# Layer 0 of a two-layer kernel: one order for all batches against an order written out for each batch and engine

### What is the reference?

```
x = x + xattn(layernorm(x), ctx, ...)                 # scores 512x64 a batch, softmax, values
y = layernorm(x); xln = ln1(y)
att = (sigmoid(xln @ Wr) * (xln @ Wv)) @ Wo; state = xln @ Ws
h = ln2(y + att)
bids = conf * capital * difficulty + h @ W_aff;  winner = argmax(bids)     # of 3
hr = square(relu(h @ K[e]));  out[e] = hr @ V[e]      # e = 0, 1
out[2] = (h @ W1) * sigmoid(state @ W2) @ W3
x = x + y + att + out[winner] * scale
```

### Which lines change?

Every engine's list of layer 0 is written out from the first to the last piece, each in an order of its own, and the order differs from batch to batch. `front`, `batch`, `tile` and `Fori` go. The waits on PSUM that stood in PE's pieces stand in PE's list now. In the steady part tile t runs beside the front of batch t+4 and later, and `turn_x1` of a batch comes before `trans_down` of the batch ahead of it. `scores` becomes `scores_first` and `scores_last`, with the bias as one matmul of 256 columns (`cs` is stored four times over); `bid_scores` becomes `bids_first` and `bids_last`. The full squares of chunks 1, 4 and 6 are a DVE product. The iotas and DVE's four tables move into the setup.

```diff
-            ms, vs, cs = sb("ms", [P, KC, S]), sb("vs", [P, C]), sb("cs", [1, S])
+            ms, vs, cs = sb("ms", [P, KC, S]), sb("vs", [P, C]), sb("cs", [1, NT * S])
...
+            ON_DVE = (1, 4, 6)
...
-                    def scores(b):
+                    def score(t):
+                        dst = pa[:, t * S:(t + 1) * S]
+                        for c in range(KC):
+                            m = pe.matmul(dst, fm_a[:, c, t * P:(t + 1) * P], ms[:, c, :], start=False, stop=(c == KC - 1), skip_group_check=True)
+                        return m
+
+                    def scores_first(b):
                         pe.wait_ge(fm0_done, b + 1)
                         pe.wait_ge(small_loaded, 64 * b + 64)
-                        for t in range(NT):
-                            dst = pa[:, t * S:(t + 1) * S]
-                            for c in range(KC):
-                                pe.matmul(dst, fm_a[:, c, t * P:(t + 1) * P], ms[:, c, :], start=(c == 0), stop=False)
-                            m = pe.matmul(dst, ones[:, :], cs[:, :], start=False, stop=True)
+                        pe.matmul(pa[:, 0:NT * S], ones[:, :], cs[:, :], start=True, stop=False, skip_group_check=True)
+                        for t in range(NT // 2):
+                            score(t)
+
+                    def scores_last(b):
+                        for t in range(NT // 2, NT):
+                            m = score(t)
                         m.then_inc(scores_done, 1)
...
+                    def square(c):
+                        def piece(t):
+                            v.wait_ge(relu_done, HC * t + c + 1)
+                            after(v, rlo_done, HC * t + c - 1)
+                            v.tensor_tensor(hr_sq[:, c % 2, :], hr_r[:, c % 2, :], hr_r[:, c % 2, :], ALU.mult).then_inc(rsq_dve, 1)
+                        return piece
```

More of the change, by code:

```diff
@@ L970, in _ @@
+                    square(7)(16)
+                    normal_text(16)
                 @block.tensor
@@ new lines, in _ @@
+                    mixed(0)
+                    both(0)
+                    stats2(0)
+                    attended(1)
+                    normal2(0)
+                    stats1(1)
+                    stats0(2)
+                    norms1(1)
+                    h_low(0)
+                    shift0(2)
+                    bids(0)
+                    gate_up(0)(0)
+                    gate_up(1)(0)
+                    gate_low(0)(0)
+                    gate_low(1)(0)
+                    shift(2)
@@ new lines, in _ @@
+                    low(hi1_done, lo1_done)(1)
+                    total(2)
+                    evacuate(0)
+                    slots_(0)
+                    gated(1)
+                    low(hi2_done, lo2_done)(1)
+                    mixed(1)
+                    stats2(1)
+                    both(1)
+                    attended(2)
+                    normal2(1)
+                    stats1(2)
+                    stats0(3)
+                    h_low(1)
+                    norms1(2)
+                    shift0(3)
@@ new lines, in _ @@
+                    mixed(4)
+                    stats2(4)
+                    both(4)
+                    square_low(3)(1)
+                    normal2(4)
+                    attended(5)
+                    square(4)(1)
+                    stats1(5)
+                    square_low(4)(1)
+                    stats0(6)
+                    norms1(5)
+                    t_low(2)
+                    shift0(6)
+                    h_low(4)
+                    square_low(5)(1)
+                    bids(4)
@@ new lines, in _ @@
+                    slots_(4)
+                    square_low(2)(2)
+                    gated(5)
+                    collect(1)
+                    low(hi2_done, lo2_done)(5)
+                    stats3(1)
+                    mixed(5)
+                    shift3(1)
+                    both(5)
+                    stats2(5)
+                    attended(6)
+                    normal2(5)
+                    square_low(3)(2)
+                    square(4)(2)
+                    stats1(6)
+                    stats0(7)
@@ new lines, in _ @@
+                    square_low(2)(3)
+                    both(6)
+                    stats2(6)
+                    attended(7)
+                    normal2(6)
+                    square(4)(3)
+                    square_low(3)(3)
+                    stats1(7)
+                    stats0(8)
+                    norms1(7)
+                    h_low(6)
+                    shift0(8)
+                    square_low(4)(3)
+                    bids(6)
+                    square_low(5)(3)
+                    gate_up(0)(6)
@@ new lines, in _ @@
+                    square(1)(4)
+                    total(8)
+                    square_low(1)(4)
+                    gated(7)
+                    largest(3)
+                    low(hi2_done, lo2_done)(7)
+                    square_low(2)(4)
+                    mixed(7)
+                    both(7)
+                    stats2(7)
+                    square_low(3)(4)
+                    attended(8)
+                    normal2(7)
+                    square(4)(4)
+                    stats1(8)
@@ new lines, in _ @@
+                    square_low(2)(5)
+                    stats2(8)
+                    both(8)
+                    square_low(3)(5)
+                    normal2(8)
+                    attended(9)
+                    square(4)(5)
+                    stats1(9)
+                    square_low(4)(5)
+                    stats0(10)
+                    norms1(9)
+                    square_low(5)(5)
+                    h_low(8)
+                    shift0(10)
+                    square(6)(5)
@@ new lines, in _ @@
+                    mixed(10)
+                    square_low(2)(7)
+                    stats2(10)
+                    both(10)
+                    square_low(3)(7)
+                    attended(11)
+                    normal2(10)
+                    square(4)(7)
+                    stats1(11)
+                    stats0(12)
+                    norms1(11)
+                    h_low(10)
+                    shift0(12)
+                    square_low(4)(7)
+                    square_low(5)(7)
@@ new lines, in _ @@
+                    square_low(1)(9)
+                    mixed(12)
+                    square_low(2)(9)
+                    stats2(12)
+                    both(12)
+                    square_low(3)(9)
+                    attended(13)
+                    normal2(12)
+                    square(4)(9)
+                    stats1(13)
+                    stats0(14)
+                    norms1(13)
+                    square_low(4)(9)
+                    h_low(12)
+                    shift0(14)
```

2563 lines of the change are left out of this document (2362 added, 201 removed).

### What did one profiled run look like?

How to read it: one execution, slowest core, us unless ns; L and a number is a source line. 1 busy time by engine, 2 the same in 40 slices (tenths; PEclk the granted TensorE clock), 3 DMA queues, 4 the chain that set the end, 5 groups by cost and what they waited for, 6 DMA issues and landing times. The chain is left out here.

```text
span 1807.8 us, 27211 instructions
## 1 busy us (share of the span) xinstructions
PE 1471.5 (81%) x8399; PEld 1147.0 (63%) x8441; DVE 1144.7 (63%) x2967; ACT 975.0 (54%) x1484; POOL 344.8 (19%) x311
## 2 busy tenths in 40 slices
PE   5734667999899999999999987771886977999996
PEld 1223556788778777787877876661554325787875
DVE  4643444567566756676667653331788986888985
ACT  2212214555665566455655564452895815878783
POOL 1100101110122012210221011005540012343430
PEclk9656677989899989998999999895898989999998
DMA  6840102433444334433543345653220001111111
GB/s 178 286 118 17 40 12 87 135 125 114 145 152 139 123 124 157 144 133 115 167 133 128 122 140 176 196 178 122 79 78 8 0 15 33 59 59 58 58 59 36
DMA packets 115172, 192.01 MB, mean 106 GB/s; under 512 B 18033, under 2 KB 84145, under 8 KB 115058
## 3 DMA queue, kind: packets, MB, share of 16 engines
q1 hardware_dynamic: 96256, 145.64, 25.7%
q0 software_dynamic: 13664, 43.28, 6.8%
q10 hardware_dynamic: 5170, 2.10, 0.6%
HBM read 134.08 MB, written 57.97 MB: 106 GB/s over the span
## 5 line engine op out<-in xcount | busy, mean ns | idle before, releaser
L899 ACT ACTIVATE hr_r<-pair 128x512 f32<-128x512 f32 x136 | 79.9, 588 | 159.5 <-PE pair L158 159.1
L156 PE MATMUL pair<-kv_ring,hr_lo 128*128 128x256 f32 x544 | 158.5, 291 | 3.9 <-DVE acc_s L1364 3.9
L157 PE MATMUL pair<-kv_ring,hr_hi 128*128 128x256 f32 x544 | 155.1, 285 | 0.0
L158 PE MATMUL pair<-kv_ring,hr_hi 128*128 128x256 f32 x544 | 155.0, 285 | 0.0
L1955 POOL DMA_INDIRECT ff<-x_scratch,slots x64 | 89.0, 1391 | 241.5 <-POOLq L1434 140.5
L156 PE MATMUL pair<-th_hi,kv_ring 128*128 128x512 f32 x272 | 114.4, 420 | 24.1 <-issue 15.6
L1357 DVE TENSOR_TENSOR hr_lo<-hr_sq,hr_hi 128x512 fp32r<-128x512 f32 x136 | 94.0, 692 | 53.1 <-ACT hr_sq L913 25.6
L1975 ACT ACTIVATE ff<-pair,hbs,s1h 128x512 f32<-128x512 f32 x128 | 95.5, 773 | 55.5 <-PE pair L2045 50.0
L762 POOL TENSOR_TENSOR rs<-var,neg_half 128x8 f32<-128x8 f32 x16 | 32.1, 2003 | 441.1 <-DVE var L1213 441.1
L156 PEld LDWEIGHTS pair<-kv_ring,hr_lo 128*128 128x128 f32 x544 | 105.8, 195 | 12.7 <-issue 9.4
L157 PE MATMUL pair<-th_lo,kv_ring 128*128 128x512 f32 x272 | 108.4, 399 | 0.0
(11 more groups left out here) (389 smaller groups left out, 4334.0 us busy)
## 6 DMA issues: line engine op xcount, KB each, us to landing
kv_ring<-expert_scratch SPq DMA_DIRECT2D x136, 512.0 KB, 3.7
acc_s<-rows_scratch SPq DMA_DIRECT2D x17, 528.0 KB, 5.2
xn_s<-rows_scratch SPq DMA_DIRECT2D x17, 512.0 KB, 3.9
x_scratch<-acc_s SPq DMA_DIRECT2D x17, 512.0 KB, 5.2
text_scratch<-text SPq DMA_DIRECT2D x17, 512.0 KB, 3.9
expert_scratch<-expert_space POOLq DMA_DIRECT2D x2, 4096.0 KB, 21.2
x_in<-in_x SPq DMA_DIRECT2D x16, 512.0 KB
out<-ff SPq DMA_DIRECT2D x16, 512.0 KB, 2.9
```

The source lines that it names most:

```text
L156: pe.matmul(dst, st[1], mv[0], start=start, stop=False, skip_group_check=True)
L157: pe.matmul(dst, st[0], mv[1], start=False, stop=False, skip_group_check=True)
L158: return pe.matmul(dst, st[0], mv[0], start=False, stop=stop, skip_group_check=True)
L899: s.activation(hr_r[:, c % 2, :], up_ps[:, (c % 2) * T:(c % 2 + 1) * T], ACT.Relu).then_inc(relu_done, 1)
```

### How fast was the old version?

| | |
|---|---|
| Median of 3 runs | 1795.3 us (1792.99 to 1796.29) |
| Profiled execution | 1809.51 us |
| its span, first to last instruction | 1807.8 us |
| mean granted clock of TensorE | 0.891 |
| PE busy | 1471.5 us (81%) |
| PE weight loads busy | 1147.0 us (63%) |
| DVE busy | 1144.7 us (63%) |
| ACT busy | 975.0 us (54%) |
| POOL busy | 344.8 us (19%) |

### What did the forecast say?

PE was taken to bound layer 0; gains of 4 start, 17 ramp, 13 scores, 50 clock, 34 waits and 4 tail, together 122 us off the 1795.3 median, gave 1673, stated as 1672, with a range of 1610 to 1765.

### What happened to the run time?

Faster: a run takes 5.3% less time than it did.

The changed kernel takes 1701.6 us (median of 4, 1699.6 to 1705.4) beside 1795.8 for the kernel before in the same rounds; the ratio is 0.947 (0.944 to 0.951). A second set of runs gave 1696.4 and 0.942 (0.940 to 0.945). The forecast of 1672 had the direction and most of the mechanism; it promised 123 us where 94 to 106 came. The first time lies just past the likeliest case's own range of 1640 to 1700, the second just within it.

The account below looks back on a forecast made before the run.

Parts of the forecast that it names:

- the likeliest case: The forecast of 1672 us for the whole kernel, own range 1640 to 1700, chance 0.50.
- Start: Iotas leave the loop's head: 5.5 us gained, or 3.3 if GpSimd's 8 us return before pow; 4 taken.
- Ramp: Before up(0) of tile 0, fronts run inside the previous batch's middle: 162 us against 171, gain 17.
- Scores: Four 1x64 bias matmuls become one 1x256 of 0.43 us: 1.0 saved per batch, 13 us for 13 batches.
- Clock: Splitting the unbroken bids and scores on PE mostly stops the half-clock falls: 50 of 67 us back, bounds 0 and 60.
- PE's waits: Four regular waits (act_lo, row, probs_t, xn), 51.7 us, get covered by other PE work: 34 gained, bounds 0 and 52.
- The late gate: DVE's gate, barely covered between value and output: 1.5 us left in each of twelve batches for it and its like, 18.
- Tail: Tiles running alone at layer 0's end: 4 gained of 25.9 us idle, bounds -10 and 15.
- Squares: Three of eight squares go from ACT to DVE, where PE pieces already cover them: 0 gained.
- unrolling: Writing out the loop's iterations: 0, within 1 us for each of nine.
- the clock still falls: Rival: PE's clock still falls once per batch, so the 50 us come back: 1722 us, chance 0.17.
- the chain of a batch: Slower rival: a batch's chain, not PE, sets the period; at 61.5 us per batch, 1815 us, chance 0.08.

Follow-up runs that it names:

- the six places: The changed kernel with room for six expert chunks in place of four, each asked for two pieces earlier: 1669.9 us, ratio 0.927.
- SP's order: The changed kernel with six expert-chunk places, and SP asking for chunks 4 and 5 directly behind chunk 3: 1656.5 us, ratio 0.921.
- two remedies: Kernel before with trans_up(0) between bid scores and scores: 1766.4 us; with only the scores' bias merged: 1766.6 us; both plus iotas: 1738.0 us.

### Why the prediction came out 29 us low

The profiled execution of before had some 14 us that no other had: its part behind layer 0 took 590 us, against 574 to 578 in the changed kernel and in the experiments. Taking the gains off the median was right for that reason.

*Start*: 4 forecast, 3.7 in the trace and 0.5 to 5 by itself. The smaller gain holds: GpSimd's stand is met again, 7.93 us before pow, which starts at 119.62 where 119.96 was worked out. That the stand is a load is argued, for the profile names no cause ("issue"). The Trainium skill (GPSIMD Engine Reference, Instruction dispatch) has some 6 us for the first call of a freshly loaded kernel; that the stand moves to the next instruction agrees with it, and the measured size is 8.

*Ramp*: 161.9 us against 162 forecast, with turns 46 to 48 us apart behind the first. Right.

*Scores*: the term was too small. The 1x256 costs 0.62 and not 0.43, but the eight matmuls of 64 columns became cheaper as well, which I had not considered: 1.34 per batch and not 1.0, so 17 and not 13 behind the ramp. Undoing the bias cost 27 in all, the ramp included.

*Clock*: the mechanism was right in part and the size wrong. Keeping bids and scores apart is worth 26 to 39 us in the kernel before, and in the changed one no fall follows scores any more. The 50 us were not reached. Added up from the steps of the clock, half speed behind the ramp fell from 126 to 85 us; half of that is lost, so 43 of 63 us are still lost and some 20 came back. (The 67 of the prediction came from a clock rounded to two digits.) Half speed had a second source that the prediction did not have. In the middle each of the nine remaining stretches begins in a stand of 1 us or more or within 3 us behind it, for a chunk or for fm_c (759.20 above); six other stands of 1 us or more had no fall in them or within 3 us. For the chunks the six places show the link (61 to 41 us). The stands for fm_c come right before the bids, and six of the nine falls begin within 5 us of the bids' start, so stand and narrow matmuls are not told apart there. In the changed kernel's second profile one fall needs no stand: the bids start at 606.56, and before the fall PE is busy 7.34 of 7.50 us.

```profile
602.00:609.50 7.50, 7.34 (x54) 6.49 (x53) 6.19 (x31) 6.13 (x11) 2.20 (x2) 1.00 0.54 200
609.50:612.90 3.40, 3.40 (x13) 2.81 (x12) 3.30 (x10) 3.40 (x8) 0.82 (x1) 0.50 0.26 34
```

The Trainium skill (TensorE: Matmul & The Clock Gate, Part 1) says that an idle array falls to half clock; the falls at stands go that way, though the stands are only 1.0 to 4.1 us, and those at the scores of before do not. My argument from a run's length, that 3.6 us lies between 2.9 and 4.4, did not hold up: 4.5 us passed at full clock. In that run eight transposes stand between the halves, and the bids are farther away; which of the two matters was not tried.

*PE's waits*: the four went. The run with turn_h moved ahead shows for row that it was the cover (the PE work between a piece and the one that needs its result) that removed the wait; for the other three that is argued. The late gate, for which I left 18 us, did not come. The failed step is the one on expert chunks: I saw that up() would be behind its chunk in the tail (cover 2.8 us against 4.0) and did not carry this over to the middle, where the new order has the same few pieces between the down that frees the place and the up that needs it. At the stand shown above only up(4) and down(2), 2.8 us, lie between down(1) and up(5). It comes to 22.4 us of stand in the middle (4.6 before), with a clock fall at six of them. Idle time behind the ramp fell by 90.1 - 64.6 = 25.5, where waits and tail were to give 38.

*Tail*: 4 forecast, and none seen: 31.0 us idle in 145.9 (21%) against 25.9 in 117.6 (22%), of which 13.7 is for chunks and 11.9 for the rows of two tiles. The two windows do not hold the same work, four tiles now and a little over three before.

*Squares* and *unrolling*: 0 and 0, as forecast. The DVE product, bounded at 0.6 to 0.75 us, takes 0.69; the instructions on its tile:

```profile
L3080 DVE TENSOR_TENSOR hr_sq<-hr_r x51: 680/686/694, 295.2 to 1119.4; 128x512 f32<-128x512 f32 x51
```

So behind the ramp some 20 of clock, 25.5 of idle time, 17 of scores and some 8 of work that the ramp had already done make 71 of the 78.8, of 109 forecast; the other 8 are not placed. What is lacking is clock (30) and idle time (12.5), less 4 more on scores and the 8. Six places and SP's order bring back about 40, the lacking part and more. Of the rivals, "the clock still falls" took place in part, but not behind the scores; the chain of a batch sets the ramp's period and not the middle's.

### What carries over to other kernels?

When PE's order gets tighter, recompute the cover of every prefetch that is released by PE itself (place freed by down, chunk needed by up), in the steady part and not only where the pipeline runs dry; then check what is queued ahead of it on the issuing engine. Price a stand of PE at more than its length where the clock falls with it: the nine stands of the middle with a fall add up to 18 us, and their 55 us at half speed cost another 27. Read the granted clock's steps against the timeline before taking busy time as work: at an equal busy time, 6% more matmuls ran in the same 680 us (3948 against 3718).

### What was not expected of the hardware?

A one-row matmul between groups of 64-column ones made those dearer, 0.57 against 0.455 us per group, beside its own 0.36. And two remedies that left clock falls at the scores of 8 and of 13 of 13 batches left none together.
